# A chunked linear-attention kernel: one product per step and head for state and outputs

## The diff under test

In items with outputs one product of 64 x 64 per head takes 64 columns of the map: 32 of the state, 16 of the outputs, and 16 more that belong to the next map and whose results are not used. So `mb` is addressed flat, with 16 more columns at its end. Each step has its own slot in the PSUM bank, eight of them, and the state lies in the slot too. ScalarE copies the rows of the state in two parts (partitions 0 to 31 and 64 to 95), since outputs lie between; the unit rows of `scur` stay. Outputs are copied every eighth step, behind the state's copies, as the whole bank. TensorE waits for that copy before it writes the first slot again.

```diff
-    mb = sb("mb", [P, PU, 2, RWQ])
+    mbs = sb("mb", [P, PU * 2 * RWQ + CH])
+    mb = mbs[:, 0:PU * 2 * RWQ].rearrange("p (u h x) -> p u h x", h=2, x=RWQ)
...
-    OB = 4
+    OB = 8
...
-                sp.wait_ge(o_ready, n + 2 + 1)
+                sp.wait_ge(o_read, (PU // OB) * (n + 2) + 1)
...
-                    rows = h % 2 * 2 * HD
+                    rows = h % 2 * 2 * HD + HD
...
-                jb, b = (i - 2) * NP + p, (p + 1) % 2
+                jb, b, at = (i - 2) * NP + p, (p + 1) % 2, k % OB * 2 * HD if out_q else 0
+                parts = (slice(0, HD), slice(2 * HD, 3 * HD)) if out_q else (slice(0, P),)
                 act.wait_ge(s_full, jb * PU + k + 1 + 1)
-                if out_q and k == 0:
-                    act.wait_ge(stored_o[b], ((i - 2 - NOQ) * (NP // 2) + (p - 1) // 2 + b) * 16 * HG + 1)
+                if p or k < PU - 1:
+                    for r in parts:
+                        last = act.activation(scur[r, (k + 1) % 2], psP[r, at:at + 2 * HD], ACT.Copy)
+                    last.then_inc(s_done, 1)
...
                 if out_q and k % OB == OB - 1:
-                    done = act.activation(osb[:, b, k - OB + 1:k + 1].rearrange("p u x -> p (u x)"), psP[:, 2 * HD:(OB + 1) * 2 * HD], ACT.Copy)
-                    if k == PU - 1:
-                        done.then_inc(o_ready, 1)
-                if p or k < PU - 1:
-                    act.activation(scur[:, (k + 1) % 2], psP[:, 0:2 * HD], ACT.Copy).then_inc(s_done, 1)
-                    return
+                    if k == OB - 1:
+                        act.wait_ge(stored_o[b], ((i - 2 - NOQ) * (NP // 2) + (p - 1) // 2 + b) * 16 * HG + 1)
+                    act.activation(osb[:, b, k - OB + 1:k + 1].rearrange("p u x -> p (u x)"), psP[:], ACT.Copy).then_inc(o_read, 1)
...
-                for x, w, m0 in ((0, HD, 0),) + (((2 * HD * (k % OB + 1), CH, HD),) if out_q else ()):
-                    for h, side in enumerate(sides):
-                        y = x + h // 2 * HD
-                        last = nc.tensor.matmul(psP[side.start:side.start + w, y:y + HD], mb[side, k, h // 2, m0:m0 + w],
-                                                scur[side, k % 2, h // 2 * HD:(h // 2 + 1) * HD], start=True, stop=True)
+                if out_q:
+                    if k % OB == 0:
+                        pe.wait_ge(o_read, (jb - NOQ * NP) * (PU // OB) + k // OB + 1)
+                        settle(pe, passed_pe)
+                for h, side in enumerate(sides):
+                    y = (k % OB * 2 * HD if out_q else 0) + h // 2 * HD
+                    x = (k * 2 + h // 2) * RWQ
+                    rows, w = (side, 2 * HD) if out_q else (slice(side.start, side.start + HD), HD)
+                    last = nc.tensor.matmul(psP[rows, y:y + HD], mbs[side, x:x + w],
+                                            scur[side, k % 2, h // 2 * HD:(h // 2 + 1) * HD], start=True, stop=True)
                 last.then_inc(s_full, 1)
```

More of the change, by code:

```diff
@@ L716, in chunks @@
     s_full, s_done = sem("state_full"), sem("state_ready")
-    o_ready, swapped, saved, save_steps = sem("outputs_ready"), sem("state_swapped"), sem("states_saved"), sem("save_steps")
+    o_read = sem("outputs_read")
+    swapped, saved, save_steps = sem("state_swapped"), sem("states_saved"), sem("save_steps")
     states_made = sem("states_made")
@@ L875, in link @@
                 pool.wait_ge(pool_setup, n[0] + 1)
-            for t in (lqx, rr[1], vm, tl, rec, mb, ysb, scur, eye):
+            for t in (lqx, rr[1], vm, tl, rec, mbs, ysb, scur, eye):
                 link(pool.memset(t[:], 0.0))
@@ L922, in read_state @@
             def read_state(i, p, k, out_q):
-                jb, b = (i - 2) * NP + p, (p + 1) % 2
+                jb, b, at = (i - 2) * NP + p, (p + 1) % 2, k % OB * 2 * HD if out_q else 0
+                parts = (slice(0, HD), slice(2 * HD, 3 * HD)) if out_q else (slice(0, P),)
                 act.wait_ge(s_full, jb * PU + k + 1 + 1)
-                if out_q and k == 0:
-                    act.wait_ge(stored_o[b], ((i - 2 - NOQ) * (NP // 2) + (p - 1) // 2 + b) * 16 * HG + 1)
-                if out_q and k % OB == OB - 1:
-                    done = act.activation(osb[:, b, k - OB + 1:k + 1].rearrange("p u x -> p (u x)"), psP[:, 2 * HD:(OB + 1) * 2 * HD], ACT.Copy)
-                    if k == PU - 1:
-                        done.then_inc(o_ready, 1)
-                if p or k < PU - 1:
-                    act.activation(scur[:, (k + 1) % 2], psP[:, 0:2 * HD], ACT.Copy).then_inc(s_done, 1)
-                    return
[L936 to L940, removed]
+                if p or k < PU - 1:
+                    for r in parts:
+                        last = act.activation(scur[r, (k + 1) % 2], psP[r, at:at + 2 * HD], ACT.Copy)
+                    last.then_inc(s_done, 1)
+                else:
+                    act.wait_ge(saved, i - 2 + 1)
+                    for r in parts:
+                        act.activation(save_in[r], psP[r, at:at + 2 * HD], ACT.Copy)
+                    for r in parts:
+                        last = act.activation(scur[r, (k + 1) % 2], save[r, 0], ACT.Copy)
+                    last.then_inc(s_done, 1)
+                    act.wait_ge(s_done, jb * PU + k + 1 + 2)
+                    act.sem_inc(swapped, 1)
+                if out_q and k % OB == OB - 1:
+                    if k == OB - 1:
+                        act.wait_ge(stored_o[b], ((i - 2 - NOQ) * (NP // 2) + (p - 1) // 2 + b) * 16 * HG + 1)
+                    act.activation(osb[:, b, k - OB + 1:k + 1].rearrange("p u x -> p (u x)"), psP[:], ACT.Copy).then_inc(o_read, 1)
             def body(i, has_q, make, solve, out, out_q, next_q):
```

## The computation

```python
bs1 = einsum('bhk,bhkv->bhv', kt, S)
S1 = S + at[..., :, None] * bs1[..., None, :]
S2 = exp(gft)[..., None] * S1
bs2 = einsum('bhk,bhkv->bhv', kt, S2)
S3 = S2 + at[..., :, None] * bs2[..., None, :] + kt[..., :, None] * vt[..., None, :]
o = einsum('bhk,bhkv->bhv', qt, S3)
...
out = jnp.stack([z, z, o], axis=2).reshape(B, 3 * N, H, HD)[:, -N:]
```

## The kernel as it stood

| what | value |
|---|---|
| time, median of 3 runs | 4499.58 us (4477.67 to 4506.53) |
| the profiled execution's own time | 4496.51 us |
| span in the profile | 4494.8 us |
| TensorE busy (PE) | 3667.2 us, 82% of the span |
| ScalarE busy (ACT) | 1930.0 us, 43% |
| VectorE busy (DVE) | 2478.8 us, 55% |
| records of the products of `advance` (L1198) | 24832, 933.4 us busy |
| copies of the state (L933) | 2047, 222 ns each |
| copies of outputs (L929) | 260, 384 ns each, of 128 x 256 |
| records of L1198 from 2900 to 3500 us | 7312, 16 to a step: 457 steps, 1.31 us each |
| idle TensorE from 2900 to 3500 us | 33.0 us until a copy of the state (L933) |

### One profiled run, no edit

One profiled execution on the slowest core, in us unless ns is written; L12 is line 12 of the kernel. 1 busy time (PEld: TensorE's weight loads), 2 busy tenths in 40 slices (PEclk: granted clock), 3 DMA queues, 4 the chain that ended last, 5 costly groups with the idle time before them and its releaser, 6 DMA issues. The chain is left out here.

```text
span 4494.8 us, 220692 instructions
## 1 busy us (share of the span) xinstructions
PE 3667.2 (82%) x96612; PEld 2632.9 (59%) x96612; DVE 2478.8 (55%) x4413; ACT 1930.0 (43%) x4724; POOL 643.9 (14%) x321
## 2 busy tenths in 40 slices
PE   5999399998228899999999989888888888876454
PEld 2444144443227787777777877777776777665222
DVE  3555334343596575575665676876876877000333
ACT  3666255554213434434434434555454544332342
POOL 3666345464200000000000000000000000000000
PEclk9999699999555555555555556999898988766677
DMA  2333323232334344443444544655655654222221
GB/s 73 115 115 116 121 74 117 95 114 95 128 122 159 127 160 141 141 159 136 150 148 141 168 144 140 194 177 174 192 175 161 192 171 134 81 76 58 82 81 41
DMA packets 341577, 582.85 MB, mean 130 GB/s; under 512 B 96612, under 2 KB 182544, under 8 KB 341329
## 3 DMA queue, kind: packets, MB, share of 16 engines
q1 hardware_dynamic: 338261, 574.66, 39.0%
q10 hardware_dynamic: 3068, 5.59, 0.3%
HBM read 278.86 MB, written 267.74 MB: 122 GB/s over the span
## 5 line engine op out<-in xcount | busy, mean ns | idle before, releaser
L1198 PE MATMUL c_psP<-c_scur,c_mb 64*32 64x32 f32 (+1 forms) x24832 | 933.4, 216 | 226.5 <-ACT c_scur L933 158.4
L933 ACT ACTIVATE c_scur<-c_psP 128x64 f32<-128x64 f32 x2047 | 453.9, 222 | 1347.5 <-PE c_psP L1198 1298.0
L1198 PEld LDWEIGHTS c_psP<-c_scur,c_mb 64*32 64x32 f32 (+1 forms) x24832 | 679.9, 120 | 366.9 <-issue 264.4
L1218 PE MATMUL c_psD<-c_lqx,c_rr 32*32 32x32 f32 (+1 forms) x16384 | 511.5, 233 | 190.6 <-DVEq L1103 171.9
L1251 PEld LDWEIGHTS c_psM<-c_ysb,c_ld 32*64 32x64 f32 x16384 | 477.9, 184 | 131.8 <-issue 71.8
L1218 PEld LDWEIGHTS c_psD<-c_lqx,c_rr 32*32 32x32 f32 x16384 | 391.7, 131 | 246.8 <-issue 204.8
L1251 PE MATMUL c_psM<-c_ysb,c_ld 32*64 32x32 f32 (+1 forms) x16384 | 523.3, 265 | 0.3
L1218 PE MATMUL c_psC<-c_lqx,c_r 32*32 32x16 f32 (+1 forms) x16384 | 471.7, 203 | 4.2 <-issue 4.2
L771 DVE TENSOR_TENSOR c_tmp<-c_tl 128x120 f32<-128x120 f32 (+14 forms) x480 | 408.1, 850 | 56.2 <-DVE c_rec L1122 42.1
L913 POOL COPY c_save<-c_save 128x64 f32<-128x64 f32 x34 | 13.5, 398 | 2963.4 <-ACTq L940 2960.6
L1218 PEld LDWEIGHTS c_psC<-c_lqx,c_r 32*32 32x32 f32 x16384 | 423.4, 138 | 5.2 <-issue 4.8
(11 more groups left out here) (284 smaller groups left out, 5784.9 us busy)
## 6 DMA issues: line engine op xcount, KB each, us to landing
lv_scr<-c_lv SPq DMA_DIRECT2D x128, 512.0 KB, 5.8
c_ld<-lv_scr SPq DMA_DIRECT2D x128, 512.0 KB
rec_scr<-c_rec SPq DMA_DIRECT2D x128, 384.0 KB, 4.2
c_rc<-rec_scr SPq DMA_DIRECT2D x128, 384.0 KB, 3.6
c_src<-src_scr SPq DMA_DIRECT2D x64, 656.0 KB, 6.1
c_src<-src_scr SPq DMA_DIRECT2D x64, 528.0 KB, 5.9
c_tt<-c_ttr SPq DMA_DIRECT2D x128, 256.0 KB, 2.7
gq_scr<-c_gq SPq DMA_DIRECT2D x64, 384.0 KB, 7.0
```

The lines of the kernel that those rows point to most:

```text
L933: act.activation(scur[:, (k + 1) % 2], psP[:, 0:2 * HD], ACT.Copy).then_inc(s_done, 1)
L1198: last = nc.tensor.matmul(psP[side.start:side.start + w, y:y + HD], mb[side, k, h // 2, m0:m0 + w], scur[side, k % 2, h // 2 * HD:(h // 2 ...
L1218: last = nc.tensor.matmul(ps[r, o:o + n], rr[k][r, u], lqx[r, u, x:x + n], start=True, stop=True)
```

## On the chip

Slower: a run takes 8.9% more time than it did.

| what | before | after |
|---|---|---|
| time, median of 4 runs | 4492.51 us (4477.67 to 4506.53) | 4892.84 us (4891.72 to 4898.24) |
| ratio, 95% interval | | 1.0894 [1.0854, 1.0934] |
| span of the profiled execution | 4494.8 us | 4890.6 us |
| TensorE busy (PE) | 3667.2 us | 4093.4 us |
| first to last copy of outputs | 2782.4 to 4144.1 us | 2785.4 to 4542.4 us |

The kernel became 8.9% slower. The last row says where: the stretch with outputs went from 1361.7 to 1757.0 us, 395.3 us more, and the span grew by 395.8 us. Nothing outside that stretch matters.

A forecast was written before the change was run, and what follows sets the result against it. The prediction took steps with outputs as bound by the TensorE-ScalarE chain, or by TensorE where the filler is longer. Gains of 77 + 11 = 88 us, less 28 us for clock sag, gave 4440 us, range 4370 to 4550 us.

The forecast's parts named there:

- Half as many records would take 0.16 us off TensorE and off the chain: Products in items with outputs: sixteen records become eight per step, saving 0.16 us of TensorE's share and of the chain.
- the chain: Items with outputs: products of step k, state copy, products of step k+1, alternating TensorE and ScalarE; 0.82 us a step.
- The second copy would begin 0.12 us after the first: ScalarE's state copy in items with outputs: a second copy per step, beginning about 0.12 us behind the first.
- The clock may sag, 28 us: TensorE's clock in items with outputs, 0.95 before, may sag at times with fewer records; 28 us subtracted from the gain.
- the fall to 0.53: Clock in items with outputs falls back: about 0.13 us more in 768 steps, about 4600 us; slower by over 1%: 0.23.
- 768 such steps: Steps with outputs that run beside other products; the forecast gave them an average gain of 0.10 us each, 77 us.
- the last 272: The last steps with outputs, after the 768 beside products; forecast to gain 0.04 us each, 11 us.
- The wait for the wide copy of outputs, about 0.5 us in 16 steps: At the head of each piece TensorE waits for a wider copy of outputs, costing about 0.5 us in 16 steps.
- gain of 77 + 11 us: Forecast gain in steps with outputs: 0.10 us in 768 beside products, 0.04 us in the last 272; 88 us together.

## Afterwards

### Why the prediction was wrong

The forecast was 4440 us, faster; measured were 4892.84 us. The main cause is that TensorE now runs nearly the whole stretch with outputs at its lower clock: 0.53 from 2900 to 3700 us, where it was granted 0.93 before. There the matmuls between two steps take longer (forty records that take 0.63 us at the higher clock take 1.02), and so do the new products, 0.57 us a step where the old ones took 0.36 at the higher clock. That stretch grew by 395.3 us, the span by 395.8. Two steps of the forecast failed besides, and they took away the gain that was to stand against it.

One kind of step shows what is the clock and what is the change. Four groups of eight records of other products lie between its products and the next ones. The kernel before made such steps at both clocks, first at the higher (granted 1.00), then at the lower (0.50):

```profile
3756.00 0.43 PE L1198 MATMUL c_psP<-c_scur,c_mb 64*32 64x32 f32 x16
3756.36 0.29 PE L1218 MATMUL c_psD<-c_lqx,c_rr 32*32 32x48 f32 x8
...
3756.83 0.43 PE L1198 MATMUL c_psP<-c_scur,c_mb 64*32 64x32 f32 x16
```

```profile
3226.73 0.64 PE L1198 MATMUL c_psP<-c_scur,c_mb 64*32 64x32 f32 x16
3227.29 0.38 PE L1218 MATMUL c_psD<-c_lqx,c_rr 32*32 32x48 f32 x8
...
3227.96 0.64 PE L1198 MATMUL c_psP<-c_scur,c_mb 64*32 64x32 f32 x16
```

The changed kernel's step of this kind, at the lower clock (0.50):

```profile
3004.44 0.64 PE L1208 MATMUL c_psP<-c_scur,c_mb 64*64 64x32 f32 x8
3005.01 0.38 PE L1228 MATMUL c_psD<-c_lqx,c_rr 32*32 32x48 f32 x8
...
3005.70 0.64 PE L1208 MATMUL c_psP<-c_scur,c_mb 64*64 64x32 f32 x8
```

The step takes 0.83 us at the higher clock and 1.23 at the lower in the kernel before, and 1.26 in the changed kernel. So 0.40 of the 0.43 us are the clock. The old sixteen records hold TensorE for 0.56 us at the lower clock, the new eight for 0.57.

- **Half as many records would take 0.16 us off TensorE and off the chain.** This step failed first. At the higher clock eight records with weights of 64 columns hold TensorE for 0.35 us, the sixteen with 32 and 16 columns held it for 0.36; at the lower clock it is 0.57 against 0.56. With eight records the time goes by columns of weights: at the lower clock 32, 48 and 64 columns took 0.36, 0.46 and 0.57 us a step, and the changed kernel with 32, 48 and 64 columns took 4691.68, 4793.52 and 4892.84 us. By the Trainium skill, "TensorE: Matmul & The Clock Gate", section LDWEIGHTS (loading the stationary operand), a weight load takes its columns divided by 1.2, in ns, whatever its rows; an estimate from it is 32 / 1.2 x 8 = 213 ns more a step for 64 columns instead of 32. The trace at the lower clock agrees, with 0.21 us. Half as many records did save something where no column was added: eight records of 48 columns took 0.46 us at the lower clock and 0.30 at the higher, 0.10 and 0.06 us less than the sixteen.
- **The second copy would begin 0.12 us after the first.** It was priced from a copy of another tile behind one of 128 rows. In the changed kernel the two copies of 32 rows take 0.44 us where one took 0.22, so the chain gets 0.22 us longer. A copy of another tile comes no sooner behind them: where a pair begins at 3118.46 us, the copy to `mb` begins at 3118.92. With two copies put into the kernel before, and no matmul changed, the kernel took 4734.90 us, 246 us more, and the clock in that stretch fell from 0.93 to 0.81.
- **The clock may sag, 28 us.** This term was far too small. The forecast did name the fall to 0.53 as the way to a slower kernel, at about 4600 us, but with 0.13 us a step. In a stretch of 600 us beside the other products the changed kernel makes 351 steps (2806 records, eight to a step), 1.71 us each instead of 1.31: 0.40 us a step, as both the new products and the matmuls between them run at the lower clock. By estimate 768 such steps are about 307 us, which leaves, by difference, 88 us of the 395 for the last 272.
- **The wait for the wide copy of outputs, about 0.5 us in 16 steps.** This was about right: 19.0 us in 25 waits in 800 us, which at 1.71 us a step is 0.65 us in 16 steps. The forecast's gain of 77 + 11 us had no term of its own for it.

How the parts add up was measured in one order. With the products for the outputs left out, the kernel before stayed at 4492.61 us: less work, but a clock of 0.75 instead of 0.93. The changed kernel with one copy, which differs from that one by weights of 64 columns, by the copying of outputs in eights and by a state's copy of 32 rows, took 4808.53 us in one run, at 0.53. The second copy brings it to 4892.84 us. In another order the shares differ: two copies first cost 246 us, here 84. So the parts do not simply add up: in the kernel before the second copy came with a clock of 0.81 instead of 0.93, in the changed kernel the clock is 0.53 with or without it.

What stays open is which property of the changed stretch keeps the clock down. Fewer records alone brought 0.75, two copies alone 0.81, two copies with 32-column products 0.59, with 48-column products 0.55, and 64 columns with one copy or with sixteen records 0.53 and 0.52. So the second copy is not needed for 0.53, but the merged products came with the new copying of outputs each time. No run widens the products of the kernel before and leaves its copies alone, so whether width by itself is enough was not tried.

### What to carry to other kernels

Price a merged matmul from a trace, by the columns of its weights and not by the count of instructions alone: here products of 64 columns cost as much as twice as many of 32 and 16 (0.35 against 0.36 us a step at the higher clock), and only without the 16 unused columns were they shorter (0.30). Before counting on a saving in a stretch where TensorE is granted its higher clock, find out from the trace what it did in a neighbouring stretch with the lower one; work taken away there may be paid back by the clock, as with the output products here, where a sixth of a step's records was left out and the time stayed where it was. A copy that was split in two in a chain cost a full second copy here, 0.44 us instead of 0.22.

### What the runs showed of the hardware

- The clock has two levels, 0.50 and 1.00 of 2.4 GHz; values between them are averages of a stretch. The Trainium skill, "TensorE: Matmul & The Clock Gate", section What's actually happening, names the states 1.2 and 2.4 GHz, and the traces agree. The kernel before with two copies changes between them within a few steps, as three stretches of 4 us show:

```profile
3048.00:3052.00 4.00, 2.66 (x167) 2.28 (x168) 3.65 (x7) 2.98 (x12) 0.00 (x0) 1.00 1.03 291
3052.00:3056.00 4.00, 3.35 (x163) 2.83 (x161) 3.86 (x5) 2.24 (x8) 0.00 (x0) 0.82 0.95 344
3056.00:3060.00 4.00, 3.94 (x98) 2.87 (x96) 3.90 (x4) 1.12 (x5) 0.00 (x0) 0.50 0.05 21
```

- More columns of weights cost less at the higher clock: from 48 to 64 columns eight records grew by 0.11 us at the lower clock (0.46 to 0.57) and by 0.05 us at the higher (0.30 to 0.35). By the Trainium skill, "TensorE: Matmul & The Clock Gate", section LDWEIGHTS (loading the stationary operand), an estimate is 16 / 1.2 x 8 = 107 ns. It fits the lower clock alone; at the higher the measured 0.05 us decides.
- Sixteen records with 32 and 16 columns take longer than eight with all 48: 0.56 against 0.46 us at the lower clock, 0.36 against 0.30 at the higher.
- Two copies of 32 rows, one behind the other, take twice as long as one of 128 rows of the same 64 columns: 0.44 us against 0.22.
